# Softmax maxima from the high parts of queries and keys alone, as two 64-row matmuls on the two halves of TensorE's array

## The diff under test

The difference matmul of a chunk reads rows 0 to 63 of a copy of the high queries and of the differences, the sum matmul rows 64 to 127; the low parts of the queries no longer enter the maxima. SyncE's queue copies the 64 rows of high queries of each step to both halves of `q_up`, in two alternating slots. Keys' sums and differences are formed on 64 rows each. The weights of the row of maxima are a 128-column window of a zero-padded tile in place of one column, and its output spans all 128 partitions. TensorE's loop over pairs of steps is one loop for each batch, with the last two steps of a batch written out. Two semaphores of weight loads are made one.

```diff
+        q_up = sb("q_up", [P, 2, QB], BF16)
+        negw = sb("negw", [P, P + JQ], BF16)
+        negm = negw[:, D:D + JQ]
...
+            def queries_up(l):
+                sp.wait_ge(q_copy[l], H * TH)
+                for n in range(STEPS):
+                    if n >= 2:
+                        sp.wait_ge(sum_ready[l], (n - 1) * MN)
+                    for lo in (0, D):
+                        sp.dma_start(q_up[lo:lo + D, n % 2, :], q2[0:D, n * QB:n * QB + QB]).then_inc(d_q_up[n % 2], 16)
...
             for n in range(3):
                 sp.dma_start(w_f[n], ffn0_d[n]).then_inc(d_ff0, 16)
 
+            queries_up(0)
             sp.wait_ge(pv_done[0], STEPS * LT)
...
+            queries_up(1)
             sp.wait_ge(pv_done[1], STEPS * LT)
...
+            nc.gpsimd.memset(negw[:, :], 0.0).then_inc(const_set, 1)
...
             def attention(l):
-                def max_chunks(it, c, first=False):
-
-                    for own in range(2):
-                        read, ready = ((dif_set, dif_ready), (mx_read, sum_ready))[own]
-                        at = first_banks(it, c)[own] if first else (6, dve_bank(c))[own]
-                        if not first:
-                            pe.wait_ge(read[l], it * MN + c - own)
-                        elif it * MN + c >= 3:
-                            pe.wait_ge(read[l], it * MN + c - 2)
-                        j = c // len(MCH)
-                        pe.matmul(psum[:, at, 0:MW], q1[:, ds(it * QB + j * P, P)],
-                                  (k_dif, k_sum)[own][:, ds(it // 8 * PK + MCH[c % len(MCH)], MW)],
-                                  start=True, stop=True).then_inc(ready[l], 1)
+                def max_chunks(it, b, slot, c, first=False):
+
+                    if not first:
+                        pe.wait_ge(dif_set[l], it * MN + c)
+                        pe.wait_ge(mx_read[l], it * MN + c - 1)
+                    elif it * MN + c >= 3:
+                        pe.wait_ge(dif_set[l], it * MN + c - 2)
+                        pe.wait_ge(mx_read[l], it * MN + c - 2)
+                    if c == 0:
+                        pe.wait_ge(d_q_up[slot], 16 * (l * STEPS + 2 - slot) + 16 * it)
+                    banks = first_banks(it, c) if first else (6, dve_bank(c))
+                    at, keys = c // len(MCH) * P, b * PK + MCH[c % len(MCH)]
+                    pe.matmul(psum[:, banks[0], 0:MW], q_up[0:D, slot, at:at + P], k_dif[0:D, keys:keys + MW],
+                              start=True, stop=True).then_inc(dif_ready[l], 1)
+                    pe.matmul(psum[:, banks[1], 0:MW], q_up[D:P, slot, at:at + P], k_sum[D:P, keys:keys + MW],
+                              start=True, stop=True).then_inc(sum_ready[l], 1)
 
                 def max_row(it, first=False, at=ROW_BANK):
 
...
                     if not first:
                         pe.wait_ge(exp_done[l], (it - 1) * LT)
                     for j in range(JQ):
-                        last = pe.matmul(psum[D:V1, at, j * P:j * P + P], negm[:, j:j + 1], identb[:, :],
+                        last = pe.matmul(psum[:, at, j * P:j * P + P], negw[:, j:j + P], identb[:, :],
                                          start=True, stop=True)
                     last.then_inc(row_ready[l], 1)
...
-                def step(it, first=False, more=True, last=False):
+                def step(it, b, k, first=False, last=False):
+                    ahead = b + (k + AHEAD) // 8
                     for t in range(LT):
-                        if t in MAX_AT and more:
-                            max_chunks(it + AHEAD, MAX_AT.index(t))
+                        if t in MAX_AT and ahead < BATCH:
+                            max_chunks(it + AHEAD, ahead, k % 2, MAX_AT.index(t))
                         scores(it, t, first, last)
                         if t == ROW_AT and not last:
                             max_row(it + 1, first=first)
...
                 pe.wait_ge(q_low[l], H * TH)
                 pe.wait_ge(q_copy[l], H * TH)
-                pe.wait_ge(const_set, 5)
+                pe.wait_ge(const_set, 6)
                 pe.wait_ge(kp_set[l], 2)
                 for n in range(AHEAD):
                     for c in range(MN):
                         if (n, c) == FIRST_ROW:
                             max_row(0, first=True, at=FIRST_ROW_BANK)
-                        max_chunks(n, c, first=True)
+                        max_chunks(n, 0, n % 2, c, first=True)
                 pe.wait_ge(mx_read[l], AHEAD * MN)
                 pe.wait_ge(dif_set[l], AHEAD * MN)
                 pe.wait_ge(row_set[l], 1)
-                step(0, first=True)
-                step(1)
-                pe.wait_ge(kp_set[l], 2 * BATCH)
-                with pe.Fori(1, (STEPS - AHEAD) // 2) as pair:
-                    step(pair * 2)
-                    step(pair * 2 + 1)
-                step(STEPS - 2, more=False)
-                step(STEPS - 1, more=False, last=True)
+                for b in range(BATCH):
+                    if b == 0:
+                        step(0, 0, 0, first=True)
+                        step(1, 0, 1)
+                        pe.wait_ge(kp_set[l], 2 * BATCH)
+                    with pe.Fori(4 * b + (b == 0), 4 * b + 3) as pair:
+                        for k in range(2):
+                            step(pair * 2 + k, b, k)
+                    for k in range(6, 8):
+                        step(8 * b + k, b, k, last=8 * b + k == STEPS - 1)
                 for t in range(LT - LAG, LT):
                     values(STEPS - 1, t)
...
                     dve.wait_ge(mx_read[l], it * MN + MN)
                     if not first:
                         dve.wait_ge(row_ready[l], it)
-                    nc.vector.tensor_reduce(negm[:, :], mxp[:, :].rearrange("p (j m) -> p j m", j=JQ), AX.X,
+                    nc.vector.tensor_reduce(negm, mxp[:, :].rearrange("p (j m) -> p j m", j=JQ), AX.X,
                                             ALU.max, negate=True).then_inc(max_ready[l], 1)
                 def key_pairs(b, n):
-                    one, other = halves(b)
-                    dst, op = ((k_sum, ALU.add), (k_dif, ALU.subtract))[n]
-                    nc.vector.tensor_tensor(dst[:, b * PK:b * PK + PK], one, other, op).then_inc(kp_set[l], 1)
+                    rows, dst, op = ((slice(D, P), k_sum, ALU.add), (slice(0, D), k_dif, ALU.subtract))[n]
+                    one, other = (half[rows] for half in halves(b))
+                    nc.vector.tensor_tensor(dst[rows, b * PK:b * PK + PK], one, other, op).then_inc(kp_set[l], 1)
                 def low(it, n):
                     t = LOW_DVE[n]
```

More of the change, by code:

```diff
@@ L105, in build @@
         mark = sb("mark", [P, MN])
-        negm = sb("negm", [P, JQ], BF16)
+        q_up = sb("q_up", [P, 2, QB], BF16)
+        negw = sb("negw", [P, P + JQ], BF16)
         rsum = sb("rsum", [P, JQ])
         psum = stack.enter_context(nc.psum_tensor("psum", [P, 8, 512], F32))
+        negm = negw[:, D:D + JQ]
         def bank(i):
@@ L221, in build @@
         d_x, d_ctx, d_rope = sem("d_x"), sem("d_ctx"), sem("d_rope")
-        d_att = [[sem(f"d_att{l}_{n}") for n in range(6)] for l in range(2)]
+        d_q_up = [sem(f"d_q_up{n}") for n in range(2)]
+        d_att = [[sem(f"d_att{l}_{n}") for n in range(5)] for l in range(2)]
         d_ff0, d_rot, d_gate, d_up, d_down, d_route, d_out = (
@@ L325, in _ @@
             sp.dma_start(kvw[0], a["kv"]).then_inc(d_att[0][4], 16)
-            sp.dma_start(wos[0], a["wo"]).then_inc(d_att[0][5], 16)
+            sp.dma_start(wos[0], a["wo"]).then_inc(d_att[0][4], 16)
             sp.wait_ge(k_turned, len(KV_GROUPS))
@@ L336, in _ @@
             sp.dma_start(kvw[1], a["kv"]).then_inc(d_att[1][4], 16)
-            sp.dma_start(wos[1], a["wo"]).then_inc(d_att[1][5], 16)
+            sp.dma_start(wos[1], a["wo"]).then_inc(d_att[1][4], 16)
             sp.dma_start(wq, a["wq"]).then_inc(d_att[1][3], 16)
@@ L383, in _ @@
             pool.wait_ge(const_set, 4)
+            nc.gpsimd.memset(negw[:, :], 0.0).then_inc(const_set, 1)
+            pool.wait_ge(const_set, 5)
             nc.gpsimd.memset(zeros[:, :], 0.0).then_inc(const_set, 1)
-            pool.wait_ge(const_set, 5)
+            pool.wait_ge(const_set, 6)
             nc.gpsimd.memset(ones[:, :], 1.0).then_inc(const_set, 1)
-            pool.wait_ge(const_set, 6)
+            pool.wait_ge(const_set, 7)
             pool.wait_ge(d_rope, 32)
@@ L780, in prep_group @@
                     if g == 0:
-                        pe.wait_ge(d_att[l][4], 16)
-                        pe.wait_ge(d_att[l][5], 16)
+                        pe.wait_ge(d_att[l][4], 32)
                         if l == 1:
@@ L843, in queries0 @@
                         pe.wait_ge(w_abs, 3)
-                        pe.wait_ge(const_set, 6)
+                        pe.wait_ge(const_set, 7)
```

## The program it belongs to

```python
# per layer: x (4, 256, 256), context (4, 1601, 64), 16 heads, inner size 64
scores = jnp.einsum('bshr,bhlr->bhsl', q_r, k_r)        # r = 64, l = 1601
attn = jax.nn.softmax(scores, axis=-1)
ctx_c = jnp.einsum('bhsl,bld->bhsd', attn, kv_r)
...
```

## Where the time went without the edit

| | before |
|---|---|
| time, median of 3 (lowest to highest) | 1462.94 us (1461.91 to 1469.04) |
| the profiled execution's own time | 1460.78 us |
| its span in the profile | 1458.8 us |
| TensorE (PE) matmul busy, over the span | 1369.7 us, 94% |
| ScalarE, VectorE, GpSimd busy, over the span | 1018.0, 935.0, 764.1 us |
| from 400 to 500 us: TensorE, ScalarE, GpSimd, VectorE busy | 99.59, 87.90, 67.11, 58.95 us |
| granted TensorE clock, same stretch | 1.00 |
| mean of one matmul of a chunk (L901) | 336 ns, 1024 of them |

### Its profile

One profiled execution on the slowest core, in us unless ns is written; L12 is line 12 of the kernel. 1 busy time (PEld: TensorE's weight loads), 2 busy tenths in 40 slices (PEclk: granted clock), 3 DMA queues, 4 the chain that ended last, 5 costly groups with the idle time before them and its releaser, 6 DMA issues.

```text
span 1458.8 us, 47486 instructions
## 1 busy us (share of the span) xinstructions
PE 1369.7 (94%) x15788; PEld 863.5 (59%) x15788; DVE 935.0 (64%) x2668; ACT 1018.0 (70%) x1818; POOL 764.1 (52%) x708
## 2 busy tenths in 40 slices
PE   6989999999999999677998999999999999879998
PEld 6634666666666668344333566666666666745554
DVE  6678555555555556778987855555555555675565
ACT  3678888888888884453667888888888888631111
POOL 6145666666676671001886566666667667620000
PEclk7999999999999999889999999999999999979999
DMA  9200000000000005000001000000000000300000
GB/s 301 88 0 2 2 0 0 0 0 0 0 0 0 0 1 203 0 1 29 1 0 59 3 2 0 0 0 0 0 0 0 0 0 1 129 1 1 0 16 15
DMA packets 5887, 31.19 MB, mean 21 GB/s; under 512 B 841, under 2 KB 2889, under 8 KB 3529
## 3 DMA queue, kind: packets, MB, share of 16 engines
q1 hardware_dynamic: 5828, 30.35, 5.9%
HBM read 29.30 MB, written 1.05 MB: 21 GB/s over the span
## 4 chain that ended last, share of the span: by engine, by line
POOL 39%; issue 24%; PE 23%; DVE 7%; ACT 3%; DMA 2%; POOLq 1%; SPq 0%; DVEq 0%; ACTq 0%
POOL r_w L415 38%; PE psum L1091 2%; PE psum L1093 2%; PE psum L1092 2%; PE psum L825 1%; DMA r_q<-in_kcq 1%; PE psum L827 1%; PE psum L826 1%; PE psum L1124 1%; PE psum L866 1%; POOLq L414 1%; PE psum L757 1%; PE psum L1127 1%; PE psum L1126 1%; DVE pr L1201 1%
## 5 line engine op out<-in xcount | busy, mean ns | idle before, releaser
L415 POOL TENSOR_TENSOR r_w<-pr 128x512 bf16<-128x512 f32 x512 | 536.5, 1049 | 303.2 <-ACT pr L568 285.8
L568 ACT ACTIVATE pr<-psum 128x512 f32<-128x512 f32 x768 | 458.3, 597 | 92.1 <-PE psum L927 54.7
L948 PE MATMUL psum<-v,r_w 128*128 (+2 forms) x3328 | 379.4, 192 | 0.0
L944 PE MATMUL psum<-v,pr 128*128 (+1 forms) x3072 | 354.5, 193 | 3.5 <-DVE r_ctx L1250 1.7
L946 PE MATMUL psum<-v,pr 128*128 (+1 forms) x3072 | 350.3, 193 | 0.0
L944 PEld LDWEIGHTS psum<-v,pr 128*128 128x128 bf16 x3072 | 288.4, 97 | 94.8 <-issue 20.9
L946 PEld LDWEIGHTS psum<-v,pr 128*128 128x128 bf16 x3072 | 283.8, 97 | 76.1
L926 PE MATMUL psum<-r_q,k 128*128 (+2 forms) x832 | 315.2, 379 | 3.7 <-issue 1.0
L927 PE MATMUL psum<-r_q,k 65*128 (+2 forms) x832 | 316.8, 381 | 0.0
L948 PEld LDWEIGHTS psum<-v,r_w 128*128 128x128 bf16 (+1 forms) x3328 | 307.0, 98 | 0.0
L1219 DVE CUSTOM_DVE_ANT_0 r_w<-psum,r_w 128x401 bf16<-128x401 f32 x512 | 293.7, 577 | 0.4 <-issue 0.3
(11 more groups left out here) (262 smaller groups left out, 2257.3 us busy)
## 6 DMA issues: line engine op xcount, KB each, us to landing
r_q<-in_wq SPq DMA_DIRECT2D x2, 2048.0 KB, 21.6
r_q<-in_kcq SPq DMA_DIRECT2D x2, 1536.0 KB, 20.6
r_w<-in_ff SPq DMA_DIRECT2D x3, 1024.0 KB, 8.3
r_q<-in_down SPq DMA_DIRECT2D x2, 1088.0 KB, 11.8
r_w<-in_gate SPq DMA_DIRECT2D x2, 1056.0 KB, 6.5
r_q<-in_up SPq DMA_DIRECT2D x2, 1056.0 KB, 6.4
r_ctx<-in_wo SPq DMA_DIRECT2D x1, 2048.0 KB, 31.6
r_q<-in_wo SPq DMA_DIRECT2D x1, 2048.0 KB, 12.4
```

Source lines behind the costliest of these rows:

```text
L415: nc.gpsimd.tensor_tensor(exp_low[0:rows, slot, :], exp_f[slot][0:rows], exp_high[slot][0:rows], ALU.subtract).then_inc(low_pool[l], 1)
L568: nc.scalar.activation(exp_f[SLOT_OF[t]][0:ROWS[t]], psum[0:ROWS[t], BANK_OF[t], :], ACT.Exp).then_inc(exp_done[l], 1)
L944: pe.matmul(psum[:, 4, at:at + V1], high, vt[:, 0:V1], start=t == 0 and j == 0, stop=False, skip_group_check=True)
L948: last = pe.matmul(psum[:, 4, at:at + V1], low, vt[:, 0:V1], start=False, stop=t == LT - 1, skip_group_check=True)
```

## Measured

The kernel now needs 0.56% more time.

| | before | after |
|---|---|---|
| time, median of 9 (lowest to highest) | 1465.72 us (1461.91 to 1469.04) | 1473.63 us (1469.93 to 1477.03) |
| ratio after / before, 95% interval | | 1.0056 (1.0042 to 1.0070) |
| the profiled execution's own time, its span | 1460.78, 1458.8 us | 1472.93, 1470.8 us |
| TensorE matmul busy | 1369.7 us | 1344.1 us |
| granted TensorE clock, mean | 0.973 | 0.960 |

What follows compares the result with a forecast made beforehand. The prediction took TensorE to bound the attention stages, at a full clock. Shape changes +91, row of maxima -12, copies +1, overlap -(67 to 82) gave -2 to +13 us; it leaned to +8, 1471 us, range 1445 to 1500.

Steps and rivals of the forecast that it cites:

- the side it leaned to: In a pair of maxima matmuls, the second starts a weight load later, so the pair streams in 0.20 us, not 0.17.
- A side-by-side pair costs more than it saves: Pairs of maxima matmuls in the steady steps: 67 to 82 us saved by overlap, 91 us paid for shape changes.
- The wide row of maxima gives 12 us back: Row of maxima: zero-padded weights take two shape changes, 0.19 us, off each of some 62 steps, 12 us back.
- Loops by batch give nothing: TensorE's loops in the attention: its idle time is near nothing, so looping by batch gains nothing.
- The copies cost 1 us: Copies of queries: only the first of each layer can be waited for, an estimated 1 us in all.
- The strongest way to the other side: Shape changes around half-array matmuls cost half, 0.05 us, making the kernel 34 us faster, 1429 us; no separate chance given.
- the two matmuls of a pair run one after the other: Case for the maxima pairs: no overlap at all, so +91 - 12 + 1 makes 1543 us; no separate chance given.

## Review

### Why the total came out near and several of its terms did not

The change made the kernel 0.56% slower (1465.72 to 1473.63 us), with 1471 us forecast. The main cause is the pairs of half-array matmuls: with both matmuls of every chunk put back on the full array, and all else of the change kept, the kernel took 1449.48 us, 24 us less. Of these 18.6 us lie in the steady steps, where a pair and its two changes of array shape cost more than two matmuls one after the other, and 6 in the starts of the two layers, where the pairs kept the granted clock at 0.50. Waits for the first copies of the queries add some 6 us. Against that stand the loops by batch, 10 us, and the wide row of maxima, also about 10.

Told by place: between the profiled executions, 12.2 us apart, the steady steps gain 3.3 us and the starts of the attentions lose some 16, of which 5.7 are waits and 10.5 the slower stretches behind them. Forecast were 1 us lost at the starts and some 7 us lost in the steps. The total came out near by luck, by two misses that cancel. The 8 us of the forecast were also not its own sum: with 0.14 us saved a pair, the side it leaned to, its terms give 13 us, and with 0.17 they give -2.

**A side-by-side pair costs more than it saves: right.** It was argued that a pair of half-array matmuls saves 0.14 to 0.17 us of streaming and buys two changes of array shape at 0.09 and 0.10 us, read from a matmul on 27 rows and from the row of maxima; 9 to 24 us net. With every chunk put back on the full array, one matmul after the other, steps fell from 13.69 to 13.37 us: 0.32 us a step, 0.04 a pair, 18.6 us over the 58 steady steps. The trace shows the parts: 0.09 us extra into the pair, 0.11 out of it, 0.015 at the next matmul, against 0.17 saved. The lean to a second matmul that starts 0.03 us later was wrong; they start 0.00 to 0.01 us apart. The Trainium skill (TensorEngine Tiling (Array Packing), Key Properties) says that different tiles load weights and multiply in parallel, and that a change of the tiling mode drains TensorE; the trace agrees with both.

**The wide row of maxima gives 12 us back: right, about 10.** The row of maxima, four matmuls whose weights were one column, was given 128 columns of weights; the forecast took two changes of shape off each row, 0.19 us. With all chunks on the full array, steps took 13.54 us with the narrow row (the kernel before with the loops by batch) and 13.37 us with the wide one: 0.17 us, 10 us over the 58 steady steps. These two kernels differ in more than the row, but the trace puts 0.16 of it at the row's two boundaries. Put back alone in the changed kernel, the narrow row costs only 0.09 us a step and 0.3% of the time, for there it shares a boundary with the pair that follows: 17 changes of shape a step in place of 16. The kernel before has two, so the change adds 14, as the sum had it.

**Loops by batch give nothing: wrong.** The argument was that TensorE's idle time was near nothing, 0.4 us in 100. But durations of matmuls overlap, so that a late start hides under the drain of the one before; the beat of the steps shows it: some 13.55 and 13.95 us in turn, 0.40 us more at each turn of the loop over pairs of steps, 28 times in the two layers, 11 us. With the loops alone changed on the kernel before, all steps took 13.54 us and the kernel 10 us less (0.9930, 0.9909 to 0.9952). With it 784 register instructions of one line of score matmuls became 44. That address arithmetic is the cause is the likely reading and not shown apart from the fewer turns, 11 a layer in place of 14; but the turns that are left cost nothing visible.

**The copies cost 1 us: wrong, some 6.** The argument was that only the first copy of each layer can be waited for; what stands ahead of it in the queue was left out. The wait came to 1.5 us more than before in the first layer and to 4.3 in the second, where the copies were issued behind two weight loads of 1 MB each in the same queue and took some 6.2 us to land, against 2.0 us in the median of all copies. With the first copies issued early the waits were gone and the kernel took 1.0014 of the time before in place of 1.0056, about 6 us less.

**A clock at half speed was not forecast.** The forecast took a full clock for all of the attention, as the kernel before has it in its steady steps, and had no term for a fall. Behind the first chunks of the first layer the clock stood at 0.50, the lower level, from 112 to 130 us, where the kernel before kept 1.00. It was not the wait: with no wait for a copy it fell at 110 us and stayed down to 126 as well (0.57 and 0.50). With only the 16 chunks ahead of each layer's first step on the full array, wait and all, it was back at 1.00 by 114 us and the kernel took 1.0023 of the time before. Ahead of the fall TensorE had been idle for 2.7 to 4.1 us in each of these kernels; what differs is the work behind it, 0.17 us of streaming every 0.5 us or more with pairs, 0.33 us with full-array matmuls. The Trainium skill (TensorE: Matmul & The Clock Gate, What's actually happening) says that the default state is throttled and activity releases the throttle; the runs agree. Why the clock did not fall after a pause of 2.6 us in the kernel before, while it fell to 0.50 for some 3 us after the same pause in the kernel with only the loops changed, was not settled, nor were the second dips with full-array first chunks: from 824 to 828 us of the second layer with the pairs kept in the steps, from 120 to 126 us of the first layer with no pairs at all.

**The bounds.** The strongest way to the other side, half-price changes of shape and 1429 us, did not come about: the changes cost their full 0.09 to 0.11 us. Nor did the two matmuls of a pair run one after the other (1543 us). The range of 1445 to 1500 us held.

### What to carry to other kernels

A change of array shape costs at the boundary of two neighbouring matmuls: count boundaries, not blocks, and put half-array matmuls together in longer runs (here one pair of 0.17 us between full-array work does not pay for its two, 0.20 us). Read the beat of a loop, from one event of each turn to the next, before calling an engine's idle time nothing: overlapping durations hid 0.40 us a turn. Where a phase starts, look at the queue in front of the first transfer that it needs, and at how thin the work is right behind a pause.

### What the runs showed of the hardware

- Two matmuls on rows 0 to 63 and 64 to 127, into different banks, start 0.00 to 0.01 us apart and stream 401 columns in the time of one.
- Between a full-array matmul and one of 64 rows the gap is 0.09 us beyond the streaming, and 0.11 us on the way back, behind which the next start came 0.23 us later in place of 0.21.
- With pairs in the 16 chunks ahead of the first step the granted clock stood at 0.50, the lower level, from 112 to 130 us (TensorE busy 2.0 to 3.7 of each 4 us up to 126 us, then all the time); with full-array matmuls in these chunks it was at 1.00 from 114 us on.
- The weight load for a full-array matmul behind a pair idled about 0.17 us, the time in which the pair streams (87.7 us over 512 pairs).
- One column of weights in place of 128 costs 0.31 us in and 0.31 out between full-array matmuls, where the wide form took 0.22 and 0.24.
- A 64 KB copy within the chip's memory took 2.0 us in the median of 128; behind two loads of 1 MB the first step's two copies were there some 6.2 us after the issue.
